# The low part of the attention outputs, split by token tile over VectorE and GpSimd

### What does this kernel compute?

```python
x = x + attn(layernorm(x)); x = x + ffn(layernorm(x))
# attn: q = x@Wq+bq; k, v = split((x@Wdown+bdown)@Wup+bup); rope on q and k (one rotation per token)
#   att = softmax(einsum('bthd,btgd->bthg', q, k) / sqrt(32)); out = einsum('bthg,btgd->bthd', att, v)
#   return out.reshape(B, T, 512) @ Wout + bout
# ffn: s = x@Win+bin; h = relu(s[...,None]*W1+b1); g = einsum('btmh,mh->btm', h, W2)+b2; return g@Wout2+bout2
```

### What does the change do?

`oT_hi` is written by two ScalarE copies, one for each token tile. `oT_lo` of tile 0 is subtracted by VectorE, after the turned probabilities and before the key turns; that of tile 1 by GpSimd, where the whole was before, once both copies are done. `out_product` of tile 0 waits for VectorE's half and that of tile 1 for GpSimd's. The load of the next `o_heads` waits for both.

```diff
+        def of_tile(turned, t):
+            return turned[:, :, t].rearrange("p c q j -> p q c j")
 # sync engine, load of o_heads
                     wait_block(sp, o_moved, 16, s - 2)
+                    wait_block(sp, oT0_split, 1, s - 3)
                     wait_block(sp, oT_split, 1, s - 3)
 # GpSimd
             def outputs_lo(b):
                 wait_block(pool, o_in, 16 * QUAD, b)
-                wait_block(pool, oT_hi, 1, b)
-                nc.gpsimd.tensor_tensor(by_quadrant(oT[LO]), o_heads[:, :, :, :, :].rearrange("p q c t d -> p q (c t) d"),
-                                        by_quadrant(oT[HI]).bitcast(F32), ALU.subtract).then_inc(oT_split, 1)
+                wait_block(pool, oT_hi, TILES, b)
+                nc.gpsimd.tensor_tensor(of_tile(oT[LO], 1), o_heads[:, :, :, 1, :], of_tile(oT[HI], 1).bitcast(F32),
+                                        ALU.subtract).then_inc(oT_split, 1)
 # ScalarE, outputs_hi
-                nc.scalar.copy(by_quadrant(oT[HI]),
-                               o_heads[:, :, :, :, :].rearrange("p q c t d -> p q (c t) d")).then_inc(oT_hi, 1)
+                for t in range(TILES):
+                    nc.scalar.copy(of_tile(oT[HI], t), o_heads[:, :, :, t, :]).then_inc(oT_hi, 1)
 # VectorE
+            def outputs_lo(b):
+                wait_block(dve, o_in, 16 * QUAD, b)
+                wait_half(oT_hi, b, 0)
+                nc.vector.tensor_tensor(of_tile(oT[LO], 0), o_heads[:, :, :, 0, :], of_tile(oT[HI], 0).bitcast(F32),
+                                        ALU.subtract).then_inc(oT0_split, 1)
 # VectorE, step
                     turn_probs(s - 1)
+                if live(s - 2):
+                    outputs_lo(s - 2)
                 if live(s):
                     turn(s, k_done, k_col, BANK_XT, k_turned)
 # VectorE, tail
                 split_lo(e, x2T_hi, x2T[HI], x2T[LO], x2T_split, BANK_OT)
+                outputs_lo(f)
                 add_x1(f, f % 2)
 # TensorE, out_product
-                wait_block(pe, oT_split, 1, b)
+                if t == 0:
+                    wait_block(pe, oT0_split, 1, b)
+                else:
+                    wait_block(pe, oT_split, 1, b)
```

More of the change, by code:

```diff
@@ L223, in preln_block @@
         oT_hi = sem("oT_hi")
+        oT0_split = sem("oT0_split")
         oT_split = sem("oT_split")
@@ L250, in preln_block @@
         PASSES = ((HI, HI), (HI, LO), (LO, HI))
-        def by_quadrant(turned):
-            return turned[:, :, :, :, :].rearrange("p c t q j -> p q (c t) j")
+        def of_tile(turned, t):
+            return turned[:, :, t].rearrange("p c q j -> p q c j")
         def live(b):
```

### What did one profiled run look like?

One profiled execution on the slowest core, in us unless ns is written; L12 is line 12 of the kernel. 1 busy time (PEld: TensorE's weight loads), 2 busy tenths in 40 slices (PEclk: granted clock), 3 DMA queues, 4 the chain that ended last, 5 costly groups with the idle time before them and its releaser, 6 DMA issues.

```text
span 902.0 us, 26360 instructions
## 1 busy us (share of the span) xinstructions
PE 825.0 (91%) x10496; PEld 687.0 (76%) x10496; DVE 675.4 (75%) x1006; ACT 550.6 (61%) x1129; POOL 615.3 (68%) x559
## 2 busy tenths in 40 slices
PE   4879999999999999999999999999999999998645
PEld 3768887787888778888888788888778788877534
DVE  4698787788878778887777788778778887877412
ACT  5646566656755666676566657755665676554333
POOL 3588778667667776766777677667766766767330
PEclk9989999999999999999999999999999999999877
DMA  8344443344344334444433344444334444443111
GB/s 241 109 129 133 141 125 116 107 153 149 130 143 146 101 105 132 151 130 143 145 116 115 107 151 143 134 143 134 107 102 144 151 128 144 125 115 105 62 60 48
DMA packets 59173, 114.21 MB, mean 127 GB/s; under 512 B 16000, under 2 KB 32896, under 8 KB 59136
## 3 DMA queue, kind: packets, MB, share of 16 engines
q1 hardware_dynamic: 59136, 113.70, 41.2%
HBM read 54.93 MB, written 33.55 MB: 98 GB/s over the span
## 4 chain that ended last, share of the span: by engine, by line
PE 56%; POOL 17%; issue 13%; ACT 8%; DVE 3%; DMA 1%; POOLq 0%; ACTq 0%; SPq 0%; DVEq 0%
PE ps L1031 21%; POOL oT_lo L461 8%; PE ps L977 7%; PE ps L1002 7%; PE ps L922 4%; PE ps L1044 4%; ACT h_ffn L601 4%; PE ps L960 4%; PE ps L988 3%; POOL x1b L478 3%; PE ps L946 3%; PE ps L1058 2%; ACT oT_hi L555 2%; POOL prob L453 2%; POOL rstd L445 1%
## 5 line engine op out<-in xcount | busy, mean ns | idle before, releaser
L642 ACT ACTIVATE g_parts<-ps,b_col 64x128 fp32r<-64x128 f32 x64 | 23.3, 363 | 188.1 <-PE ps L1002 187.3
L601 ACT ACTIVATE h_ffn<-s_ffn,b_col,w_col 128x256 f32<-128x256 f32 x256 | 132.8, 591 | 2.9
L453 POOL TENSOR_TENSOR prob<-prob,p_rsum 128x512 f32<-128x512 f32 x64 | 66.8, 1064 | 85.9 <-DVE p_rsum L795 85.9
L461 POOL TENSOR_TENSOR oT_lo<-o_heads,oT_hi 128x1024 fp32r<-128x1024 f32 x32 | 76.8, 2400 | 59.3 <-ACT oT_hi L555 59.3
L1031 PE MATMUL ps<-wo_hi,oT_hi 128*128 128x512 f32 x256 | 74.2, 412 | 36.7 <-POOL oT_lo L461 36.7
L1031 PEld LDWEIGHTS ps<-wo_hi,oT_hi 128*128 128x128 f32 x256 | 46.6, 192 | 58.0 <-issue 29.7
L419 POOL TENSOR_TENSOR k_col<-k_col,bk_col 128x1024 f32<-128x1024 f32 x32 | 77.3, 2415 | 15.6 <-DVE k_col L738 15.6
L822 DVE TENSOR_TENSOR x<-ps,x_res 128x512 f32<-128x512 f32 x64 | 44.3, 691 | 54.5 <-PE ps L1031 54.5
L738 DVE STREAM_TRANSPOSE k_col<-ps 128x512 f32<-128x512 f32 x64 | 64.3, 1080 | 24.9 <-PE ps L1016 24.8
L419 POOL TENSOR_TENSOR q_col<-q_col,bq_col 128x1024 f32<-128x1024 f32 x32 | 77.3, 2414 | 1.3 <-DVE q_col L738 1.3
L419 POOL TENSOR_TENSOR v_col<-v_col,bv_col 128x1024 f32<-128x1024 f32 x32 | 77.3, 2417 | 0.0
(11 more groups left out here) (115 smaller groups left out, 2123.1 us busy)
## 6 DMA issues: line engine op xcount, KB each, us to landing
x_tok<-in_L_attn_x_dram SPq DMA_DIRECT2D x32, 512.0 KB, 4.1
k_diag<-k_col SPq DMA_DIRECT2D x128, 128.0 KB, 2.4
x_res<-in_L_attn_x_dram SPq DMA_DIRECT2D x32, 512.0 KB, 4.8
o_dram<-o_quad SPq DMA_DIRECT2D x32, 512.0 KB, 2.7
o_heads<-o_dram SPq DMA_DIRECT2D x128, 128.0 KB, 3.0
out_dram<-out_tok SPq DMA_DIRECT2D x32, 512.0 KB, 3.4
p_diag<-pT SPq DMA_DIRECT2D x256, 32.0 KB, 1.9
h_ffn<-in_L_attn_Wq_dram SPq DMA_DIRECT2D x1, 1024.0 KB, 9.3
```

Source lines behind the costliest of these rows:

```text
L453: nc.gpsimd.tensor_tensor(prob[:, t], prob[:, t], p_rsum[:, t, :].unsqueeze(2).to_broadcast([P, QUAD * R, H]), ALU.mult).then_inc(p_ready, 1)
L461: nc.gpsimd.tensor_tensor(by_quadrant(oT[LO]), o_heads[:, :, :, :, :].rearrange("p q c t d -> p q (c t) d"), by_quadrant(oT[HI]).bitcast(F ...
L601: last = nc.scalar.activation(h_ffn[:, n, :], s_ffn[:, :], ACT.Relu, bias=b1_col[:, n:n + 1], scale=w1_col[:, n:n + 1])
```

### What were the times without the change?

| | before |
|---|---|
| median of 3 runs | 907.27 us |
| the profiled execution, its own time | 903.74 us |
| its span | 902.0 us |
| TensorE matmul busy | 825.0 us (91%) |
| TensorE weight load busy | 687.0 us (76%) |
| VectorE busy | 675.4 us (75%) |
| GpSimd busy | 615.3 us (68%) |
| ScalarE busy | 550.6 us (61%) |
| mean granted TensorE clock | 0.977 |

### What was predicted before the run?

The prediction took TensorE, busy 91% of the span, to bound the kernel. Removing its wait before the output product, 29 or so steps times 0.85 us, about 24 us, took 907 to 883 us, range 877 to 895.

### Did it help?

The kernel now needs 3.9% less time.

The changed kernel takes 872.38 us (869.48 to 873.33, 4 runs) against 907.16 us (906.16 to 907.96, 4 runs): ratio 0.9612, 95% interval 0.9587 to 0.9636, so 34.8 us less.

A forecast was written before the change was run, and what follows sets the result against it.

The forecast's parts named there:

- what bounds, and when each piece comes: TensorE bounds, busy 91%; tile 0's low part ready near 426.1, GpSimd's half near 427.2, key turns 426.1 to 428.1.
- the price lies off the path: Later key and query turns on VectorE delay nothing; its later work slips 0.5 us inside its 1.33 us wait for `x`.
- 29 or so steps times 0.85 us: TensorE's wait before the output product: 0.85 us gained in each of 29 or so steps, about 24 us in all.
- a little over 0.9 us: Between last value matmul and output product: the part lost in each step of the 1.21 us from start to start.
- the 0.80 us of the wait's row: TensorE's wait before the output product, mid-span: 27 times for 27.1 us, one of 6.2 us, the other 26 averaging 0.80 us.
- no gain in the tail: Tail's 7.45 us wait left as is: VectorE's half comes behind two other subtractions of about 0.7 us each.
- The named way to slower: VectorE hands on keys and second query tile late; TensorE waits later, 30 steps grow 0.2 us, 913 us; slower: chance 0.04.

### Why the prediction found the place and the sign, and missed the size

The forecast was 883 us (877 to 895), and 872.38 us was measured, 4.6 us under the range. The main cause of the outcome: TensorE no longer stops before the attention's output product. It used to wait there in every step for GpSimd's single subtraction of both tiles; now tile 0's low part is ready 1.1 us before it is wanted. A step fell from 26.06 to 24.98 us, and the 28 steps of the middle alone make 29.8 us of the 31.7 us between the two traces. What does it is the hand-over by tile: with both tiles on GpSimd, one instruction each with a semaphore each, and none on VectorE, the kernel took 870.27 us (ratio 0.9611 to before, that of the change 0.9612). VectorE's part is not needed. With the same work on every engine, but VectorE's subtraction behind the key turns so that tile 0 is ready too late, the kernel took 897.06 us.

- **Held: what bounds, and when each piece comes.** The forecast set tile 0 ready at 426.1, GpSimd's half at 427.2, the key turns from 426.1 to 428.1 on the clock of the old trace. The new trace, moved by 14.55 us, has 426.11, 427.28 and 426.03 to 428.03.
- **Held: the price lies off the path.** GpSimd now waits 0.83 us for the key turns, and TensorE does not notice. VectorE's 1.33 us of waiting before its sum of `x` is gone whole, and not by 0.5 us as forecast, since TensorE's product also ends sooner. With a further 0.69 us of VectorE work in each step (one SBUF input) a step grew by 0.03 us, and the kernel took 873.26 us.
- **Failed: the sum, "29 or so steps times 0.85 us".** The term per step was mis-sized: it measured 1.08 us. (The product is also 24.65 us and not 24, which gives 882 us.) The forecast had read "a little over 0.9 us" from start to start, and then came down toward the 0.80 us of the wait's row, for which it gave no reason. That row counts idle time only from the modelled end of the last matmul, 0.40 us after its start, while running matmuls follow each other at 0.23 us (four in 0.91 us). So it hides about 0.16 us: from start to start the stop shrank by 0.97 us, from 1.21 to 0.24 us. The other 0.12 us is in the first four matmuls behind the stop, 1.19 us against 1.07 us behind a running product. The forecast had even divided the slow 1.19 us group to get the pace of a running one. 30 steps of 1.08 us would have given 907 - 32 = 875 us. That is still 2 us under the stated range, whose lower end of 877 us allowed no more than 1.0 us in each of 30 steps: the range was too narrow on that side by the same mistake.
- **Held: no gain in the tail.** VectorE's half stands behind two other subtractions there, and the wait for the last block went from 7.45 to 7.86 us.
- **Left open.** About 3 us of the 34.8 us. The two traces differ by 31.7 us, and the profiled execution of before took 903.74 us where its median is 907.16 us. No trace of a slower execution of before was compared, so where these 3 us lie is not shown.
- **The named way to slower** (halted VectorE hands on the second query turn too late) did not occur: the turn ends 1.0 us before TensorE loads for its second product. With VectorE's subtraction done twice the turn did come too late and the second product's weight load stood idle for 0.21 us, but this cost only some 0.06 us a step. That kernel took 894.71 us because tile 0's low part was late: VectorE's second subtraction was held while GpSimd's ran (1.80 us in place of 0.69 us).

How much margin each part has was measured as well. With the per-tile wait alone undone (TensorE waits for both halves before tile 0) it is 878.85 us, some 6 us lost by the traces (0.19 us a step) and 9 us by the ratios to before, since GpSimd ends just as TensorE wants to start. With VectorE's subtraction moved behind the key turns it is 897.06 us: tile 0 is then ready behind the value product again, and 0.91 of the 1.08 us a step is lost. Undoing the split of ScalarE's copy alone was not tried. An estimate for both tiles on GpSimd: in that run's step ScalarE's first half copy lets GpSimd start at 412.28, and tile 0 is ready some 0.4 us before TensorE loads at 414.02. A single copy (1.03 us from 411.60) would end at 412.63 and GpSimd's 1.30 us at about 414.0, just as TensorE wants it. So there the margin comes from the split of the copy.

### What carries over to other kernels?

When an engine waits for one long instruction that serves two consumers, first cut it by consumer and give each cut its own semaphore, on the engine that has it, and cut the copy ahead of it in the same way; here that brought the whole gain, and the second engine added nothing. Size such a stop by start-to-start times on either side of it, including the first few instructions behind it, and compare with the same stretch where nothing waits: the idle number of the wait's row (0.80 us) was a quarter short of what a step gave back (1.08 us). Before a subtraction of two SBUF tiles goes to VectorE, look at what GpSimd runs in the same moment.

### What did the runs show of the hardware?

- **VectorE with two SBUF operands stops while GpSimd reads two of its own.** The 128x512 subtraction took 0.69 us when it started first and 1.80 us when it started 0.04 us after GpSimd's, ending 0.56 us behind it. In the first step of the changed kernel, where VectorE came 0.71 us after GpSimd (63.53 and 62.82), the same instruction took 1.14 us and ended 0.55 us behind GpSimd's. With an instruction of one SBUF input in that place, 128x512 `bn_stats` took 0.69 us beside the same GpSimd instruction. The other way round GpSimd pays: its key bias took 2.71 us instead of 2.43 us where it started 0.24 us after VectorE's subtraction, and from its start to that of the query bias it was 2.67 us instead of 2.39 us. The Trainium skill's page "SBUF — State Buffer", section "Who interferes with whom", says that a VectorE instruction with two SBUF inputs contends with a GpSimd instruction that reads SBUF, and that one with at most one SBUF input, outside the 2-port performance modes, does not. The traces agree on both counts. In the changed kernel's middle steps VectorE's 0.69 us escapes it only because ScalarE's copy of tile 0 is done about 0.57 us before that of tile 1, so that VectorE starts first.
- **A stop on TensorE costs more than its wait, however short it is here.** Where the first output matmul started 0.33, 0.76, 1.02 or 1.21 us behind the last value matmul, its group of four 128x512 matmuls took 1.18 or 1.19 us; where it started 0.24 us behind, as in a running product, 1.07 or 1.08 us. With TensorE waiting for both halves every other step had only 0.27 us there, and the next group still started 1.03 us later and not 0.91 us. All this is with a granted clock of 1.00 (2.4 GHz) in these stretches of before and of the three kernels that stop.
- **A short stop need not show as a wait.** With TensorE waiting for both halves, a step was 0.19 us longer than in the changed kernel, yet the matmul row shows neither idle time nor what ended it; only the weight load's row shows "issue", 0.36 us.
